# Attention scores in tiles of 32 queries, four heads and 96 keys, in place of 64 queries, two heads and 128 keys

## The chip, the cores and the metric

The kernel runs on one core of a Trainium2 chip. The metric is the device time of one execution in microseconds (us), the median of several runs.

## What is computed

One block of a macaron network on x of shape 8 batches x 512 tokens x 256 channels: half a feed-forward layer (layer norm, ternary weights), windowed attention, and the same half feed-forward layer again. The change lies in the attention alone. It has 16 query heads and 4 key heads of 128 channels, so 4 query heads share a key head, and a query sees itself and the 64 tokens before it:

```python
q = _rope(q); k = _rope(k)                 # NQ, NKV, HD = 16, 4, 128
k = jnp.repeat(k, rep, axis=1); v = jnp.repeat(v, rep, axis=1)
scores = jnp.einsum('bhqd,bhkd->bhqk', q, k) / np.sqrt(HD)
allowed = (j <= i) & (i - j <= WINDOW)     # WINDOW = 64
scores = jnp.where(allowed[None, None], scores, -jnp.inf)
weights = jax.nn.softmax(scores, axis=-1)
out = jnp.einsum('bhqk,bhkd->bhqd', weights, v)
out = out.transpose(0, 2, 1, 3).reshape(b, s, NQ * HD)
return out @ Wo + bo
```

## The kernel before

The order of the work is written out by hand: one table of step names for each engine (TENSOR, VECTOR, SCALAR, GPSIMD, SYNC), with a row for the first batch, the middle ones and the last. `program` turns a table into a list of steps, and every engine runs its list from front to back; semaphores tie the lists together. A step's letter says what it is: Q and K project a head and apply the rotary embedding, V the values, S the scores, T the transposed probabilities, W the weighted values, O the output projection; YT, FO and XT are feed-forward and layer-norm work.

Attention goes by units: a batch has 16 of them, one for each key head g and block t of 128 queries, 128 units in all. A unit passes through these steps:

- ACT copies the mask into a bank of PSUM (`mask_bank`, L1110 and L1114), so that the score matmuls add to it.
- PE computes the scores (`scores`, L655): 4 matmuls in float32, each with 128 stationary columns (2 heads x 64 queries, from q_s) and 128 moving columns (keys, from k_s). The chip's program holds each of them as 2 weight loads and 2 matmul instructions, so there are 8 of each for a unit.
- DVE takes the row maxima (`max_of`, L875), ACT the exponentials and their sums (`exp_of`, L1094, 4 instructions), DVE the inverse sums (L881), and POOL scales the probabilities (`normalize_probs`, L1215).
- PE transposes the probabilities (`transpose_probs`, L716, 4 instructions); ACT copies them out rounded to float32r (L1126), and DVE keeps the remainder (L893).
- PE multiplies them with the values (`values`, L639, output heads_p, 6 matmuls with 256 moving columns); ACT and DVE copy the heads out (L1120, L887); PE projects them (`project`, L639, output attn_p, 12 matmuls).

All matmuls other than scores and transposes are products of float32r pairs (high x high, high x low, low x high) and share line L639. The queries lie in q_s as [chunk of 64 queries, head, query], written by DVE (`rope_products`, L920) and completed by POOL (`rope_add`, L1226). In heads_p a matmul writes 4 runs of 64 columns (one for each head), since the order there is [head, chunk, query]; in attn_p it writes one run of 256.

Of the kernel before, what the change touches and what calls it, by code (L numbers as in the profile page):

```python
# [32 lines left out]
BF16 = mybir.dt.bfloat16  # L33
# [14 lines left out]
CHUNK = WINDOW  # L48
BLOCKS = SEQ // P
# [118 lines left out]
        gamma0i scale0n scale1n half0i bias0n bias1n w1i ascale0n ascale1n w3i w6i w8i K0n Q0n  # L168
        Q1n Q2n Q3n
# [127 lines left out]
def block_kernel(nc, x, x_transposed, wq, wk, wv, wo, ffn_wT, columns, rows, rope_tables, mask, ident, out):  # L297
# [3 lines left out]
    with ExitStack() as ctx:  # L301
# [19 lines left out]
        q_s = [sb(f"q_s{i}", [P, SEQ // CHUNK, GROUP, CHUNK]) for i in range(NKV)]  # L321
# [27 lines left out]
        mask_s = sb("mask_s", [P, 2, P], BF16)  # L349
# [52 lines left out]
        exp_ready = sem("exp_ready")  # L402
        inv_ready = sem("inv_ready")
# [108 lines left out]
        def as_roped(x, ap):  # L512

            return ap.rearrange("p (c q) -> p c q", q=CHUNK) if x[0] == "Q" else ap

# [15 lines left out]
        def transposed(x):  # L531

            return ("XT" if x[0][0] == "a" else "YT" + x[0][-1], *x[1:])

# [95 lines left out]
        def _(pe):  # L630
# [12 lines left out]
            def scores(x):  # L643
                u, (g, t), b = unit(x), group_block(x), x[2]
                if t == 0:

                    pe.wait_ge(rope_added, ROPED["Q", GROUP * g + GROUP - 1, b] + 1)

                pe.wait_ge(mask_ready, u + 1)
                dst = scores_p[x[1] % 2]  # L650
                for cc in range(2):
                    c = 2 * t + cc
                    w0 = CHUNK * max(c - 1, 0)
                    for pair in range(2):
                        mm = nc.tensor.matmul(dst[:, 2 * cc + pair, :], q_s[g][:, c, 2 * pair:2 * pair + 2, :],  # L655
                                              k_s[:, g, w0:w0 + P], start=False, stop=True,
                                              skip_group_check=True)
                mm.then_inc(scores_ready, 1)
# [32 lines left out]
            def values(x):  # L691
# [7 lines left out]
                def window(cc):  # L699
                    c = 2 * t + cc  # L700
                    src, at = (v_s, max(c - 1, 0) // 2) if c == 0 or c % 2 else (v_odd, c // 2 - 1)
                    return (heads_p[:, :, cc, :], lambda s: src[:, s, at, g * HD:(g + 1) * HD],
# [9 lines left out]
            def transpose_probs(x):  # L712

                pe.wait_ge(probs_ready, unit(x) + 1)
                for k in range(4):
                    mm = nc.tensor.transpose(probsT_p[:, k, :], probs[:, x[1] % 2, k, :], identf[:, :])  # L716
# [148 lines left out]
        def _(dve):  # L865
# [6 lines left out]
            def max_of(x):  # L872
                i = x[1] % 2
                dve.wait_ge(scores_ready, unit(x) + 1)
                nc.vector.tensor_reduce(neg_max[:, i, :], scores_p[i][:, :, :], AX.X, ALU.max,  # L875
# [200 lines left out]
        def _(act):  # L1076
# [10 lines left out]
            def exp_of(x):  # L1087
# [5 lines left out]
                for k in range(4):  # L1093
                    ins = nc.scalar.activation(probs[:, i, k, :], scores_p[i][:, k, :], ACT.Exp,  # L1094
# [3 lines left out]
            def mask_bank(x):  # L1098
# [9 lines left out]
                bank = scores_p[x[1] % 2][:, :, :]  # L1108
                if group_block(x)[1] == 0:
                    nc.scalar.activation(bank.rearrange("p (c k) n -> p c k n", c=2),  # L1110
                                         mask_s[:, :, :].unsqueeze(2).to_broadcast([P, 2, 2, P]),
                                         ACT.Copy).then_inc(mask_ready, 1)
                else:
                    nc.scalar.activation(bank, mask_s[:, 1:2, :].to_broadcast([P, 4, P]), ACT.Copy).then_inc(mask_ready, 1)  # L1114
# [74 lines left out]
        def _(pool):  # L1189
# [22 lines left out]
            def normalize_probs(x):  # L1212
                i = x[1] % 2
                pool.wait_ge(inv_ready, unit(x) + 1)
                nc.gpsimd.tensor_tensor(probs[:, i, :, :], probs[:, i, :, :],  # L1215
                                        inv_sum[:, i, :].unsqueeze(2).to_broadcast([P, 4, P]),
# [56 lines left out]

            def residual(x):
# [13 lines left out]
            for x in POOL_STEPS:  # L1288
                {"probs": normalize_probs, "scale1": scale_of, "scale2": scale_of, "scale3": scale_of, "ascale": scale_of,
                 "K": rope_add, "Q": rope_add, "bias1": bias_residual, "bias2": bias_residual, "bias3": bias_residual,  # L1290
                 "residual": residual, "half": halve_bias, "gamma": halve_gamma,
# [3 lines left out]
def constants():  # L1295
# [10 lines left out]
    q = np.arange(P)[:, None] % CHUNK  # L1306
    key = np.arange(P)[None, :]

    windowed = (key - CHUNK <= q) & (q - (key - CHUNK) <= WINDOW)
    causal = key <= q  # L1310
    mask = np.stack([causal, windowed], axis=1)
# [37 lines left out]
```

## Time and profile before

| | us |
|---|---|
| median of 3 runs (800.24 to 801.41) | 800.35 |
| the profiled execution | 801.87 |
| its span, first to last instruction | 800.0 |
| PE busy (matmuls) | 784.6 (98%) |
| DVE busy | 641.6 (80%) |
| ACT busy | 493.6 (62%) |
| POOL busy | 486.6 (61%) |
| mean granted TensorE clock | 0.992 of full speed |

PE is the TensorE matmul, PEld its weight load, DVE VectorE, ACT ScalarE, POOL GpSimd, SP SyncE. Busy time is the time in which an instruction of the engine is under way. Matmuls overlap: one of 275 ns can start 111 ns after the one before it, so the time that a group of matmuls costs is read from when it starts and when the next group starts, not from the duration of one.

### The profile page before, as it was taken

The page shows a single profiled execution, that of the slowest core. Times are in us where ns is not written, and L with a number is a line of the kernel's source. Part 1 is how long each engine was busy: PE and PEld are TensorE (multiplying, and loading weights), DVE is VectorE, ACT ScalarE, POOL GpSimd, SP SyncE. Part 2 cuts the span into 40 slices and gives each one's busy share as a digit, 9 for nine tenths or more (in the row PEclk, how much of TensorE's full clock was granted, in tenths as well). Part 3 has the DMA queues.
Part 4 walks back from the last instruction along what each step waited for, and adds up shares of the span by engine and source line. Part 5 has one row for each costly group of instructions (what it writes and reads, how often), then busy time and mean ns, then how long its engine had stood idle before and what let it go on. Part 6 is the DMA issues. An engine that isn't in the chain of part 4 may idle for free.

```text
span 800.0 us, 16143 instructions
## 1 busy us (share of the span) xinstructions
PE 784.6 (98%) x5658; PEld 733.1 (92%) x5658; DVE 641.6 (80%) x1325; ACT 493.6 (62%) x1595; POOL 486.6 (61%) x469
## 2 busy tenths in 40 slices
PE   6999999999999999999999999999999999999997
PEld 5788999999999999999999999999999999999996
DVE  4788977988779886898778887798877988687756
ACT  3166565766747576566657657476665757655673
POOL 3569744777357764478546775477645766446443
PEclk7999999999999999999999999999999999999999
DMA  8292415333243422524244242533324342243400
GB/s 295 46 232 56 105 41 142 83 80 93 53 120 93 119 54 53 153 58 121 53 95 117 58 115 51 135 80 87 86 55 119 93 123 50 58 101 75 112 14 27
DMA packets 54353, 74.08 MB, mean 93 GB/s; under 512 B 7168, under 2 KB 30208, under 8 KB 54272
## 3 DMA queue, kind: packets, MB, share of 16 engines
q1 hardware_dynamic: 53712, 72.71, 37.0%
q8 instruction: 45, 0.74, 0.4%
q10 hardware_dynamic: 560, 0.34, 0.2%
q14 instruction: 36, 0.29, 0.1%
HBM read 14.30 MB, written 4.19 MB: 23 GB/s over the span
## 4 chain that ended last, share of the span: by engine, by line
PE 91%; DVE 3%; ACT 2%; issue 1%; POOL 1%; DMA 1%; ACTq 0%; POOLq 0%; DVEq 0%
PE job_p L639 32%; PE attn_p L639 22%; PE scores_p L655 13%; PE heads_p L639 11%; PE probsT_p L716 6%; PE job_p L811 4%; PE job_p L789 2%; ACT probs L1094 1%; DMA columns_s<-columns 1%; PE job_p L802 1%; ACT headsT L1120 0%; POOL q_s L1226 0%; DVE neg_max L875 0%; PE heads_p L855 0%; DVE q_s L920 0%
## 5 line engine op out<-in xcount | busy, mean ns | idle before, releaser
L1094 ACT ACTIVATE probs<-scores_p,neg_max 128x128 f32<-128x128 f32 x512 | 181.2, 378 | 60.3 <-DVE neg_max L875 60.2
L1215 POOL TENSOR_TENSOR probs<-probs,inv_sum 128x512 f32<-128x512 f32 x128 | 134.1, 1048 | 129.5 <-DVE inv_sum L881 129.5
L639 PE MATMUL attn_p<-wo_s,headsT 128*128 128x256 f32 x1536 | 208.9, 286 | 1.4 <-ACT headsT L1120 1.4
L639 PE MATMUL job_p<-xnT,wq_s 128*128 128x512 f32 x768 | 206.0, 403 | 0.7 <-DVE q_s L920 0.4
L639 PEld LDWEIGHTS attn_p<-wo_s,headsT 128*128 128x128 f32 x1536 | 196.2, 191 | 7.1 <-ACT headsT L1120 2.0
L1226 POOL TENSOR_TENSOR q_s<-q_s,rope_swap 128x512 f32<-128x512 f32 x128 | 164.6, 1293 | 42.3 <-DMA rope_swap<-rope_sin 41.9
L1120 ACT ACTIVATE headsT<-heads_p,columns_s 128x512 fp32r<-128x512 f32 x128 | 88.7, 693 | 123.2 <-PE heads_p L639 122.7
L639 PEld LDWEIGHTS job_p<-xnT,wq_s 128*128 128x128 f32 x768 | 135.7, 189 | 25.9 <-DVE q_s L920 1.3
L655 PE MATMUL scores_p<-k_s,q_s 128*128 128x128 f32 x1024 | 135.1, 275 | 0.0
L909 DVE SCALAR_TENSOR_TENSOR rope_sin<-job_p,columns_s,rope_t 128x512 f32<-128x512 f32 x160 | 119.2, 745 | 18.3 <-PE job_p L639 17.6
L655 PEld LDWEIGHTS scores_p<-k_s,q_s 128*128 128x128 f32 x1024 | 126.7, 192 | 2.5 <-POOL q_s L1226 0.2
L875 DVE TENSOR_REDUCE neg_max<-scores_p 128x4 f32<-128x512 f32 x128 | 87.4, 683 | 44.1 <-PE scores_p L655 44.0
L887 DVE SCALAR_TENSOR_TENSOR headsT<-heads_p,columns_s,headsT 128x512 fp32r<-128x512 f32 x128 | 94.8, 741 | 29.3 <-ACT headsT L1120 28.9
L1094 ACT ACTIVATION_READ_ACCUMULATOR probs<-scores_p,neg_max 128x1 f32 x512 | 111.0, 217 | 0.0
L893 DVE TENSOR_TENSOR probsT<-probsT_p,probsT 128x512 fp32r<-128x512 f32 x128 | 86.9, 679 | 15.5 <-ACT probsT L1126 15.4
L1126 ACT ACTIVATE probsT<-probsT_p 128x512 fp32r<-128x512 f32 x128 | 76.8, 600 | 33.3 <-PE probsT_p L716 32.9
L920 DVE SCALAR_TENSOR_TENSOR q_s<-job_p,columns_s,rope_t 128x512 f32<-128x512 f32 x128 | 95.0, 742 | 0.0
L639 PE MATMUL heads_p<-probsT,v_s 128*128 128x256 f32 x480 | 90.8, 284 | 0.0
L716 PE MATMUL probsT_p<-identf,probs 128*128 128x128 f32 x512 | 77.0, 273 | 1.5 <-POOL probs L1215 1.4
L639 PEld LDWEIGHTS heads_p<-probsT,v_s 128*128 128x128 f32 x480 | 73.6, 191 | 0.1
L1226 POOL TENSOR_TENSOR k_s<-k_s,rope_swap 128x512 f32<-128x512 f32 x32 | 41.4, 1293 | 43.1 <-DMA rope_swap<-rope_sin 42.9
L639 PE MATMUL heads_p<-probsT,v_odd 128*128 128x256 f32 x288 | 66.3, 285 | 0.3 <-DVE probsT L893 0.2
(91 smaller groups left out, 1000.1 us busy)
## 6 DMA issues: line engine op xcount, KB each, us to landing
rope_swap<-rope_sin SPq DMA_DIRECT2D x320, 128.0 KB, 2.4
v_odd<-v_s SPq DMA_DIRECT2D x64, 192.0 KB, 3.2
x_in<-x SPq DMA_DIRECT2D x15, 256.0 KB, 3.2
out<-x_res SPq DMA_DIRECT2D x15, 256.0 KB, 2.5
x_tr<-x_transposed SPq DMA_DIRECT2D x7, 512.0 KB, 5.1
q_s<-wq SPq DMA_DIRECT2D x3, 512.0 KB, 10.2
q_s<-wo SPq DMA_DIRECT2D x2, 512.0 KB, 10.1
x_res<-wo SPq DMA_DIRECT2D x2, 512.0 KB, 6.1
```

What stands on the lines that cost most here:

```text
L639: mm = nc.tensor.matmul(dst, a(p), b(q), start=clears and i == 0, stop=len(pairs) == 1, skip_group_check=True)
L655: mm = nc.tensor.matmul(dst[:, 2 * cc + pair, :], q_s[g][:, c, 2 * pair:2 * pair + 2, :], k_s[:, g, w0:w0 + P], start=False, stop=True, sk ...
L716: mm = nc.tensor.transpose(probsT_p[:, k, :], probs[:, x[1] % 2, k, :], identf[:, :])
L875: nc.vector.tensor_reduce(neg_max[:, i, :], scores_p[i][:, :, :], AX.X, ALU.max, negate=True).then_inc(max_ready, 1)
L887: nc.vector.scalar_tensor_tensor(out=flat_heads(headsT[:, 1]), in0=flat_heads(heads_p[:, :]), scalar=bv_s[:, g:g + 1], in1=flat_heads(head ...
L893: nc.vector.tensor_tensor(probsT[:, 1, :, :], probsT_p[:, :, :].rearrange("p (c a) n -> p c (a n)", c=2), probsT[:, 0, :, :].bitcast(F32), ...
L909: nc.vector.scalar_tensor_tensor(out=rope_sin[:, r, :], in0=bank[:, :], scalar=bias, in1=sin_t, op0=ALU.add, op1=ALU.mult).then_inc(rope_s ...
L920: nc.vector.scalar_tensor_tensor(out=roped(x), in0=as_roped(x, bank[:, :]), scalar=bias, in1=as_roped(x, cos_t), op0=ALU.add, op1=ALU.mult ...
L1094: ins = nc.scalar.activation(probs[:, i, k, :], scores_p[i][:, k, :], ACT.Exp, bias=neg_max[:, i, k:k + 1], accum_out=row_sum[:, i, k:k + 1])
L1120: nc.scalar.activation(flat_heads(headsT[:, 0]), flat_heads(heads_p[:, :]), ACT.Identity, bias=bv_s[:, g:g + 1]).then_inc(heads_hi, 1)
L1215: nc.gpsimd.tensor_tensor(probs[:, i, :, :], probs[:, i, :, :], inv_sum[:, i, :].unsqueeze(2).to_broadcast([P, 4, P]), ALU.mult).then_inc( ...
L1226: nc.gpsimd.tensor_tensor(roped(x), roped(x), as_roped(x, rope_swap[:, r, :]), ALU.add).then_inc(rope_added, 1)
```

## The change

The unit of work stays (128 queries of 4 heads), and so do the tables of steps but for one. A score matmul now takes 32 queries of all 4 heads as its 128 stationary columns, and only the 96 keys that these 32 queries can see as its moving columns (32 and 64 at the start of the sequence). The bank of scores holds 4 x 96 columns; mask, maxima, exponentials and scaling work on these. The queries lie in q_s as [chunk of 32, head, query], so DVE and POOL write them in runs of 32. The transposes still take 128 columns: of each pair of matmuls, the first takes its own 96 probabilities and 32 zeros behind them (`pad`, a new step of POOL, writes these zeros once), the second the zeros and its own 96 (`probs_window`). The rows that come out are then [32 queries, head], so the matmuls of `values` write heads_p in 8 runs of 32 columns.

```diff
 CHUNK = WINDOW
+SUB = P // GROUP
+REACH = SUB + WINDOW
 BLOCKS = SEQ // P
...
     "prologue": """
-        gamma0i scale0n scale1n half0i bias0n bias1n w1i ascale0n ascale1n w3i w6i w8i K0n Q0n
-        Q1n Q2n Q3n
+        gamma0i scale0n scale1n half0i bias0n bias1n w1i ascale0n ascale1n w3i w6i pad0i w8i K0n
+        Q0n Q1n Q2n Q3n
     """,
...
         lnT = sb("lnT", [P, 2, 2, EC, 2 * P], F32R)
-        q_s = [sb(f"q_s{i}", [P, SEQ // CHUNK, GROUP, CHUNK]) for i in range(NKV)]
+        q_s = [sb(f"q_s{i}", [P, SEQ // SUB, GROUP, SUB]) for i in range(NKV)]
         k_s = sb("k_s", [P, NKV, SEQ])
...
         half_b, bo_t = rows_s[:, 0, :], rows_s[:, 1, :]
-        mask_s = sb("mask_s", [P, 2, P], BF16)
+        mask_s = sb("mask_s", [P, 4, REACH], BF16)
         identf = sb("identf", [P, P])
...
         exp_ready = sem("exp_ready")
+        padded = sem("padded")
         inv_ready = sem("inv_ready")
...
         def as_roped(x, ap):
-            return ap.rearrange("p (c q) -> p c q", q=CHUNK) if x[0] == "Q" else ap
+            return ap.rearrange("p (c q) -> p c q", q=SUB) if x[0] == "Q" else ap
...
             return ("XT" if x[0][0] == "a" else "YT" + x[0][-1], *x[1:])
+        def probs_window(x, k):
+            row = probs[:, x[1] % 2, 2 * (k // 2):2 * (k // 2) + 2, :].rearrange("p k n -> p (k n)")
+            at = 0 if k % 2 == 0 else P if group_block(x)[1] == 0 and k == 1 else REACH
+            return row[:, at:at + P]
...
                 pe.wait_ge(mask_ready, u + 1)
                 dst = scores_p[x[1] % 2]
-                for cc in range(2):
-                    c = 2 * t + cc
-                    w0 = CHUNK * max(c - 1, 0)
-                    for pair in range(2):
-                        mm = nc.tensor.matmul(dst[:, 2 * cc + pair, :], q_s[g][:, c, 2 * pair:2 * pair + 2, :],
-                                              k_s[:, g, w0:w0 + P], start=False, stop=True,
-                                              skip_group_check=True)
+                for k in range(4):
+                    at = 4 * t + k
+                    keys = (SUB * (at - 2), REACH) if at > 1 else (0, SUB * (at + 1))
+                    mm = nc.tensor.matmul(dst[:, k, 0:keys[1]], q_s[g][:, at, :, :], k_s[:, g, keys[0]:sum(keys)],
+                                          start=False, stop=True, skip_group_check=True)
                 mm.then_inc(scores_ready, 1)
...
                 def window(cc):
                     src, at = (v_s, max(c - 1, 0) // 2) if c == 0 or c % 2 else (v_odd, c // 2 - 1)
-                    return (heads_p[:, :, cc, :], lambda s: src[:, s, at, g * HD:(g + 1) * HD],
+                    return (heads_p[:, :, cc, :].rearrange("p h (a q) -> p a h q", q=SUB), lambda s: src[:, s, at, g * HD:(g + 1) * HD],
                             lambda s: probsT[:, s, cc, :])
...
             def transpose_probs(x):
+                if unit(x) == 0:
+                    pe.wait_ge(padded, 1)
                 pe.wait_ge(probs_ready, unit(x) + 1)
                 for k in range(4):
-                    mm = nc.tensor.transpose(probsT_p[:, k, :], probs[:, x[1] % 2, k, :], identf[:, :])
+                    mm = nc.tensor.transpose(probsT_p[:, k, :], probs_window(x, k), identf[:, :])
                 mm.then_inc(probsT_ready, 1)
...
             def max_of(x):
                 dve.wait_ge(scores_ready, unit(x) + 1)
-                nc.vector.tensor_reduce(neg_max[:, i, :], scores_p[i][:, :, :], AX.X, ALU.max,
+                nc.vector.tensor_reduce(neg_max[:, i, :], scores_p[i][:, :, 0:REACH], AX.X, ALU.max,
                                         negate=True).then_inc(max_ready, 1)
...
                     wait_split(act, 6)
                 for k in range(4):
-                    ins = nc.scalar.activation(probs[:, i, k, :], scores_p[i][:, k, :], ACT.Exp,
+                    ins = nc.scalar.activation(probs[:, i, k, 0:REACH], scores_p[i][:, k, 0:REACH], ACT.Exp,
                                                bias=neg_max[:, i, k:k + 1], accum_out=row_sum[:, i, k:k + 1])
...
                     act.wait_ge(exp_ready, u - 1)
-                bank = scores_p[x[1] % 2][:, :, :]
-                if group_block(x)[1] == 0:
-                    nc.scalar.activation(bank.rearrange("p (c k) n -> p c k n", c=2),
-                                         mask_s[:, :, :].unsqueeze(2).to_broadcast([P, 2, 2, P]),
-                                         ACT.Copy).then_inc(mask_ready, 1)
-                else:
-                    nc.scalar.activation(bank, mask_s[:, 1:2, :].to_broadcast([P, 4, P]), ACT.Copy).then_inc(mask_ready, 1)
+                kinds = mask_s[:, :, :] if group_block(x)[1] == 0 else mask_s[:, 3:4, :].to_broadcast([P, 4, REACH])
+                nc.scalar.activation(scores_p[x[1] % 2][:, :, 0:REACH], kinds, ACT.Copy).then_inc(mask_ready, 1)
...
             def normalize_probs(x):
                 pool.wait_ge(inv_ready, unit(x) + 1)
-                nc.gpsimd.tensor_tensor(probs[:, i, :, :], probs[:, i, :, :],
-                                        inv_sum[:, i, :].unsqueeze(2).to_broadcast([P, 4, P]),
+                nc.gpsimd.tensor_tensor(probs[:, i, :, 0:REACH], probs[:, i, :, 0:REACH],
+                                        inv_sum[:, i, :].unsqueeze(2).to_broadcast([P, 4, REACH]),
                                         ALU.mult).then_inc(probs_ready, 1)
...
                 pool.wait_ge(rows_in, 16)
                 nc.gpsimd.tensor_scalar(half_b, half_b, 0.5, None, ALU.mult).then_inc(bias_ready, 1)
+            def pad(_):
+                wait_split(pool, 6)
+                nc.gpsimd.memset(probs[:, :, :, REACH:P], 0.0).then_inc(padded, 1)
...
                  "K": rope_add, "Q": rope_add, "bias1": bias_residual, "bias2": bias_residual, "bias3": bias_residual,
-                 "residual": residual, "half": halve_bias, "gamma": halve_gamma,
+                 "residual": residual, "half": halve_bias, "pad": pad, "gamma": halve_gamma,
                  "offset": mean_offset, "center": center, "w": split_low}[x[0]](x)
...
     sinT = (np.concatenate([np.sin(angles), -np.sin(angles)]) * scale).astype(np.float32)
-    q = np.arange(P)[:, None] % CHUNK
-    key = np.arange(P)[None, :]
-    windowed = (key - CHUNK <= q) & (q - (key - CHUNK) <= WINDOW)
-    causal = key <= q
-    mask = np.stack([causal, windowed], axis=1)
+    q = np.arange(P)[:, None] % SUB
+    key = np.arange(REACH)[None, :]
+    windowed = (key >= q) & (key <= q + WINDOW)
+    mask = np.stack([key <= q, key <= q + SUB, windowed, windowed], axis=1)
     return cosT, sinT, np.where(mask, 0.0, MASKED), np.eye(P)
```

The tables set the order, and it moves at one step only. PE, the first scores of the program and what follows, before (scores_p are the scores, probsT_p the transposed probabilities, heads_p the weighted values, job_p the projections):

```order
L655 MATMUL scores_p<-k_s,q_s 128x128 x8
L639 MATMUL job_p<-xnT,wq_s 128x512 x6
L639 MATMUL job_p<-wv_s,xnT 128x256 x12
L716 MATMUL probsT_p<-identf,probs 128x128 x4
L639 MATMUL job_p<-xnT,wq_s 128x512 x6
L639 MATMUL heads_p<-probsT,v_s 128x4x64 x6
```

And with the change:

```order
L666 MATMUL scores_p<-k_s,q_s 128x32
L666 MATMUL scores_p<-k_s,q_s 128x64
L666 MATMUL scores_p<-k_s,q_s 128x96 x6
L649 MATMUL job_p<-xnT,wq_s 128x512 x6
L649 MATMUL job_p<-wv_s,xnT 128x256 x12
L728 MATMUL probsT_p<-identf,probs 128x128 x4
L649 MATMUL job_p<-xnT,wq_s 128x512 x6
L649 MATMUL heads_p<-probsT,v_s 128x2x4x32 x6
```

The same steps stand in the same order, with as many matmuls (these rows count two units of scores); the moving columns of the scores and the shape of the output heads_p are what differs.

POOL, in the prologue, before (the L1197 rows split weights into two parts, the L1226 rows end the rotary embedding):

```order
L1197 TENSOR_TENSOR wk_s<-q_s,wk_s 128x2x384
L1197 TENSOR_TENSOR wq_s<-probs,wq_s 128x2x512
L1197 TENSOR_TENSOR wq_s<-q_s,wq_s 128x2x512
L1226 TENSOR_TENSOR k_s<-k_s,rope_swap 128x512
L1226 TENSOR_TENSOR q_s<-q_s,rope_swap 128x8x64 x4
```

And with the change:

```order
L1204 TENSOR_TENSOR wk_s<-q_s,wk_s 128x2x384
L1204 TENSOR_TENSOR wq_s<-probs,wq_s 128x2x512
L1284 MEMSET probs 128x8x32
L1204 TENSOR_TENSOR wq_s<-q_s,wq_s 128x2x512
L1233 TENSOR_TENSOR k_s<-k_s,rope_swap 128x512
L1233 TENSOR_TENSOR q_s<-q_s,rope_swap 128x16x32 x4
```

The zeros are written after the weights that were staged in probs are split, ahead of the last split and of the first rotary sums.

## Rows read from the trace of the kernel before

**Rows 1.** The page: busy time of each engine, and the chain's shares by line.

```profile
PE 784.6 (98%) x5658; PEld 733.1 (92%) x5658; DVE 641.6 (80%) x1325; ACT 493.6 (62%) x1595; POOL 486.6 (61%) x469
...
PE job_p L639 32%; PE attn_p L639 22%; PE scores_p L655 13%; PE heads_p L639 11%; PE probsT_p L716 6%; PE job_p L811 4%; PE job_p L789 2%; ACT probs L1094 1%; DMA columns_s<-columns 1%; PE job_p L802 1%; ACT headsT L1120 0%; POOL q_s L1226 0%; DVE neg_max L875 0%; PE heads_p L855 0%; DVE q_s L920 0%
```

**Rows 2.** Busy time by stretch: length, busy us (instructions) by engine, clock, DMA.

```profile
3.00:8.00 5.00, 3.30 (x17) 2.90 (x16) 2.48 (x12) 1.47 (x4) 0.00 (x0) 1.00 0.93 272
350.00:450.00 100.00, 100.00 (x739) 94.52 (x738) 82.86 (x174) 64.30 (x211) 63.38 (x61) 1.00 0.36 88
750.00:800.00 50.00, 43.83 (x333) 40.43 (x331) 34.11 (x75) 30.15 (x105) 23.03 (x24) 0.97 0.21 55
```

**Rows 3.** Chain of waits, 741 to 745: start us, us, group of PE.

```profile
741.27 0.89 PE scores_p L655 x8
742.16 1.44 PE attn_p L639 x12
743.60 0.72 PE heads_p L639 x6
744.32 0.44 PE probsT_p L716 x4
```

**Rows 4.** Groups of PE and PEld by shape: busy us, mean ns, idle before.

```profile
L655 PE MATMUL scores_p<-k_s,q_s 128*128 128x128 f32 x1024 | 135.1, 275 | 0.0
L655 PEld LDWEIGHTS scores_p<-k_s,q_s 128*128 128x128 f32 x1024 | 126.7, 192 | 2.5 <-POOL q_s L1226 0.2
L639 PE MATMUL heads_p<-probsT,v_s 128*128 128x256 f32 x480 | 90.8, 284 | 0.0
L716 PEld LDWEIGHTS probsT_p<-identf,probs 128*128 128x128 f32 x512 | 59.6, 140 | 4.9 <-POOL probs L1215 2.5
L639 PE MATMUL heads_p<-probsT,v_odd 128*128 128x256 f32 x288 | 66.3, 285 | 0.3 <-DVE probsT L893 0.2
```

**Rows 5.** Timeline of the prologue, PEld, then PE: start us, us, group.

```profile
6.49 0.30 PEld L820 LDWEIGHTS probsT_p<-thr,y 128*128 128x128 f32 x2 [1.12 <-issue]
6.71 0.30 PEld L855 LDWEIGHTS heads_p<-identf 128*128 128x128 f32 x2
...
23.68 1.88 PE L845 MATMUL scores_p<-identf 128*128 128x512 f32 x4
25.40 1.28 PE L855 MATMUL heads_p<-identf 128*128 128x128 f32 x10
```

**Rows 6.** Groups of ACT, DVE and POOL by shape: busy us, mean ns.

```profile
L1094 ACT ACTIVATE probs<-scores_p,neg_max 128x128 f32<-128x128 f32 x512 | 181.2, 378 | 60.3 <-DVE neg_max L875 60.2
L1226 POOL TENSOR_TENSOR q_s<-q_s,rope_swap 128x512 f32<-128x512 f32 x128 | 164.6, 1293 | 42.3 <-DMA rope_swap<-rope_sin 41.9
L1215 POOL TENSOR_TENSOR probs<-probs,inv_sum 128x512 f32<-128x512 f32 x128 | 134.1, 1048 | 129.5 <-DVE inv_sum L881 129.5
L875 DVE TENSOR_REDUCE neg_max<-scores_p 128x4 f32<-128x512 f32 x128 | 87.4, 683 | 44.1 <-PE scores_p L655 44.0
L1114 ACT ACTIVATE scores_p<-mask_s 128x512 f32<-128x512 bf16 x96 | 57.5, 605 | 0.5
L1226 POOL TENSOR_TENSOR k_s<-k_s,rope_swap 128x512 f32<-128x512 f32 x32 | 41.4, 1293 | 43.1 <-DMA rope_swap<-rope_sin 42.9
```

**Rows 7.** Who waited for whom, PE: us in total, times, longest.

```profile
PE probsT_p L716 <- POOL probs L1215: 1.4, 2, 1.0
PE attn_p L639 <- ACT headsT L1120: 1.4, 3, 0.8
```

**Rows 8.** Chain of waits in the first batch and in the last.

```profile
60.54 1.01 POOL probs L1215
...
781.36 0.51 DVE neg_max L875
...
781.88 1.50 ACT probs L1094 x8
```

**Rows 9.** Timeline of POOL in the prologue.

```profile
36.87 1.28 POOL L1226 TENSOR_TENSOR k_s<-k_s,rope_swap 128x512 f32<-128x512 f32 x1 [0.41 <-DMA rope_swap<-rope_sin]
```

## Prediction

> **What bounds the kernel now.** Read the page first: PE is busy 98% of the span, DVE 80%, ACT 62%, POOL 61%, and nearly the whole chain of waits is PE's; scores have 13% of it, projections, values and transposes most of the rest [rows 1]. Then the stretches: from 350 to 450 us PE is busy 100.00 of 100 at full clock, while DVE has 17 us to spare and ACT and POOL over 35; only the last 50 us leave PE 6 us idle [rows 2]. So between start and end nothing but what PE itself issues sets the time. What its groups cost stands in the chain, where each piece of PE ends as the next begins: 8 score matmuls 0.89 us (0.111 each), 12 projections 1.44 (0.120), 6 value products 0.72 (0.120), 4 transposes 0.44 (0.110) [rows 3]. The question is thus what a score matmul costs with 96 moving columns.
>
> **The score matmuls.** There were 1024 instructions with 128 columns [rows 4]. There will be 1024 again, since 4 matmuls a unit stay 4: in the 32 units with t = 0, 64 instructions take 32 columns and 64 take 64; the other 896 take 96. Each has a weight load of 128 columns, as before. Two things could set the 0.111. One is the stream of columns: a float32 matmul with 512 columns takes (25.40 - 23.68) / 4 = 0.43 us, or 0.84 ns a column [rows 5], so 128 columns are 0.107 us, just under what is seen. The other is the load. In the prologue two float32 matmuls with a single moving column are each preceded by a load; the loads start at 6.49, about 6.60, and the next one at 6.71, so 0.11 us apart though there is nothing to stream [rows 5], at full clock in that stretch [rows 2]. Loads of scores also last longer than those of the transposes, 192 against 140 ns with the same 128 x 128 tile [rows 4], which fits a load that keeps the array's input busy about twice as long. So at 128 columns stream and load are nearly equal, and the change shortens the stream (0.081 us at 96 columns) and leaves the load. I take the load as the bound: the score term hardly moves.
>
> Two rules of the Trainium skill differ here. "TensorE: Matmul & The Clock Gate", section on LDWEIGHTS, has a load cost its column count over 1.2 ns, whatever the matmul streams; an estimate from that, 107 ns for 128 columns, gives 1024 x 4 ns, 4 us at most; the one-column row agrees with it. The same page's section on the back-to-back issue gap lets an isolated matmul's gap follow its columns; that rule would give the first rival below.
>
> How much is left of 0.111? At the upper end nothing: if the next load starts only once the previous matmul has its weights, 0.111 stays, and the term is 0. At the lower end the two loads at 6.49 and 6.71 allow 0.105, since each time is rounded to 0.01: 1024 x 0.006 = 6 us less. Between them I take the transposes' 0.110 and the one-column loads' 0.110 for about 0.109 to 0.110, 2 ns less each: **-2.0 us**.
>
> **The shorter steps on ACT, DVE and POOL.** A quarter of the width goes. POOL's scaling took 1048 ns for 512 columns; in proportion, 262 ns is the most it can lose, and I take 0.24 us. The maximum took 683 ns: at most 171, I take 0.14. An exponential loses 32 columns; the mask copy's 605 ns for 512 is at most 1.18 ns a column, so 38 ns at most, I take 0.03, four times 0.12 [rows 6]. From scores to probabilities a unit gains 0.5 us of latency. In the middle that gains nothing, because PE does not wait there [rows 2]; 128 units x 0.24, 0.14 and 0.12 us only add idle time on these engines. It counts where PE waits for this chain: transposes waited for POOL 1.4 us in two places, and projections for ACT 1.4 us in three [rows 7]. The first batch's chain holds POOL's scaling (1.01 us at 60.54) just ahead of PE, so 0.24 us comes off there, and no more, since rotary sums precede it on POOL. At the end, the maximum at 781.36 and the exponentials at 781.88 (1.50 us) lie on the chain [rows 8]: 0.14 + 0.12. Some 0.7 us more may come off the other short waits of these two stretches, if nothing else is late there. Lower end 0.4 us, upper end 2.0 (four places at the full 0.5); I take **-1.2 us**.
>
> **What is added.** The zeros: one POOL instruction of 256 elements a partition, ahead of the first rotary sums. No such instruction is in the trace; below, it costs nothing, above, half of the scaling of 512 (0.52 us, rows 6). Behind it POOL waited 0.41 us for a transfer anyway [rows 9], and PE's new wait for the zeros comes with the first transposes, over 10 us later: 0. Without that cover it would be 0.1 us. The queries in runs of 32: POOL's sum took 1293 ns both into q_s in runs of 64 and into k_s in one run [rows 6], so runs cost nothing that can be seen, and DVE and POOL have room [rows 2]: 0. The values' output in 8 runs in place of 4: 4 runs cost 0.120 and one run (projections) 0.120 [rows 3], so 3 breaks are lost in the rounding, under 2 ns, and 4 more are under 3 ns: at most 2 us over 768 instructions (480 + 288, rows 4), below 0 nothing is to be had; I take 0. "Advanced Engine Details and Errata" of the Trainium skill, section on PSUM cachelines, says that a non-contiguous pattern slows matmuls significantly; these rows show none of it at runs of 64.
>
> **Sum.** -2.0 - 1.2 = -3.2 us. The profiled execution took 801.87 (span 800.0 and 1.87 around it), so it would take 798.7. The median of the runs shown, 800.35, lies 1.5 below it; less 3.2 that is **797.1**. The case spans -0.4 - 0 to -2.0 - 6.0, with these ends together unlikely: 793.5 to 798.7 is its own range.
>
> **Rivals.**
> - *The stream is the bound after all.* For it: 0.107 of 0.111 is explained by columns alone. Against it: the one-column rows. Then 896 instructions save 0.111 - 0.081 = 0.030 us (26.9), 64 save 0.111 - 0.054 (3.6) and 64 save 0.111 - 0.027 (5.4): -35.9, with the ends -37.1, **763** us. PE would stay the longest: DVE's 641.6 us are far below [rows 1]. This is also what the issue-gap rule would do. 8%.
> - *Nothing moves.* The load's hand-over stays, 0.111 remains, and of the ends only 0.4 us is gained, because rotary transfers and DVE's order set them: **800.0**. For it: between 741 and 745 everything follows PE alone [rows 3]. If the narrower tiles did not reach the instructions, it would look the same. 20%.
> - *Slower: the values' writes.* 768 matmuls write runs of 32 columns; if such a run no longer fills the way into PSUM, each takes longer, and all lie on PE's path. At 11 ns each (what products at 0.120 lie above transposes at 0.109 to 0.110) that is +8.4, in all **805.5**. It decides from 6.3 ns each (4.8 us: 3.2 of gain and 1.6 beyond). Against it: runs of 64 cost nothing. This is also what the cacheline rule would do. 6%.
>
> **How the numbers follow.** My forecast, the load as bound, has 66%. A measurement of this kernel can tell about 0.2% (1.6 us) from no change. Faster than 798.75 are the forecast and the first rival: 74%. Within 0.2%: the second, 20%. Slower: 6%. For 8 in 10 the range takes in the forecast and the case without movement, 793.5 to 800.4; the first and the third rival are left out.
>
> **What would show it.** Right: 8 score matmuls take 0.87 to 0.89 us in the chain, loads of scores still follow each other at 0.11, values stay at 0.72 for 6, PE is still busy throughout from 100 to 750 us, POOL's scaling is near 0.81 us, the maximum near 0.54, and PE's waits in the last 40 us are shorter. Wrong: groups of scores near 0.65 us (stream), values above 0.75 (runs), or new waits of PE for DVE or POOL in the middle.

## The result and the profile after

The changed kernel takes **800.25 us** (median of 20 runs, 798.99 to 802.52); the kernel before, run in turn with it, 802.07 (20 runs). The ratio is 0.9979, 95% interval 0.997 to 0.9988: 0.2% faster, 1.7 us, with 1.0 to 2.4 us in the interval. The forecast was a gain of 3.2 us. The profiled execution took 799.18 us (span 797.4; 801.87 and 800.0 before).

From the page: the busy time of each engine, and the chain's shares by line, to be read beside [rows 1].

```profile
PE 782.2 (98%) x5658; PEld 731.4 (92%) x5658; DVE 624.6 (78%) x1325; ACT 468.2 (59%) x1595; POOL 459.6 (58%) x470
...
PE job_p L649 32%; PE attn_p L649 23%; PE scores_p L666 13%; PE heads_p L649 11%; PE probsT_p L728 7%; PE job_p L823 4%; PE job_p L801 2%; DMA columns_s<-columns 1%; PE job_p L814 1%; POOL q_s L1233 0%; DVE q_s L932 0%; PE heads_p L867 0%; ACT probs L1106 0%; DVE parts L998 0%; POOL probs L1222 0%
```

ACT lost 25 us of work, POOL 27 and DVE 17; PE lost 2.4 and stays at 98%, and scores keep 13% of the chain. The groups by shape (busy us, mean ns of one | idle before) show that the narrower tiles reached every instruction; they answer to [rows 4, 6].

```profile
L666 PE MATMUL scores_p<-k_s,q_s 128*128 128x96 f32 x896 | 119.0, 273 | 0.0
L666 PEld LDWEIGHTS scores_p<-k_s,q_s 128*128 128x128 f32 x1024 | 126.7, 192 | 2.5 <-POOL q_s L1233 0.2
L1106 ACT ACTIVATE probs<-scores_p,neg_max 128x96 f32<-128x96 f32 x512 | 168.0, 352 | 53.4 <-DVE neg_max L887 53.4
L1222 POOL TENSOR_TENSOR probs<-probs,inv_sum 128x384 f32<-128x384 f32 x128 | 107.2, 838 | 140.8 <-DVE inv_sum L893 140.8
L887 DVE TENSOR_REDUCE neg_max<-scores_p 128x4 f32<-128x384 f32 x128 | 70.2, 549 | 48.1 <-PE scores_p L666 47.2
L1284 POOL MEMSET probs<- 128x256 f32 x1 | 0.3, 312 | 0.1
```

The weight loads of the scores are what they were: 1024, 126.7 us, 192 ns each. Now the chain of waits in the middle, against [rows 3]: start, length, group.

```profile
739.48 0.86 PE scores_p L666 x8
740.34 1.46 PE attn_p L649 x12
741.80 0.72 PE heads_p L649 x6
742.52 0.44 PE probsT_p L728 x4
```

Here a trap lies. The 8 scores seem to have won 0.03 us (0.89 before), 3.8 us over 128 units. But the projections behind them went from 1.44 to 1.46: the two pieces together are 2.32 us after and 2.33 before. A piece of this view ends where the group's last matmul ends, and that end is modelled from the matmul's length; a shorter last matmul hands its share to the next group. When the next group *starts* did not move. So the distance between starts is what counts, and for a whole stage it is read from the timeline of PE (start, length, group): the first key projection, and then the first output projection of unit 16, of unit 118 and of unit 127, the last. Before:

```profile
31.39 0.50 PE L639 MATMUL job_p<-xnT,wk_s 128*128 128x512 f32 x1
...
153.76 0.37 PE L639 MATMUL attn_p<-wo_s,headsT 128*128 128x256 f32 x1
...
758.00 0.40 PE L639 MATMUL attn_p<-wo_s,headsT 128*128 128x256 f32 x2
...
790.40 0.86 PE L639 MATMUL attn_p<-wo_s,headsT 128*128 128x256 f32 x5 [0.78 <-ACT headsT L1120]
```

After:

```profile
30.65 0.74 PE L649 MATMUL job_p<-xnT,wk_s 128*128 128x512 f32 x2
...
151.89 0.36 PE L649 MATMUL attn_p<-wo_s,headsT 128*128 128x256 f32 x1
...
756.21 0.40 PE L649 MATMUL attn_p<-wo_s,headsT 128*128 128x256 f32 x2
...
787.79 0.86 PE L649 MATMUL attn_p<-wo_s,headsT 128*128 128x256 f32 x5 [0.78 <-ACT headsT L1127]
```

The differences make the stages, with all kernels of the study in one table (profiled executions, us):

| kernel | before the first key projection | first batch, to unit 16 | units 16 to 118 | units 118 to 127 | rest |
|---|---|---|---|---|---|
| before | 31.39 | 122.37 | 604.24 | 32.40 | 9.59 |
| after | 30.65 | 121.24 | 604.32 | 31.58 | 9.59 |
| after, repeated (e9) | 31.12 | 121.21 | 604.33 | 31.54 | 9.59 |
| e1, 1 moving column | 30.69 | 121.60 | 604.08 | 31.53 | 9.58 |
| e2, 64 stationary columns | 30.79 | 122.90 | 613.13 | 31.81 | 9.59 |
| e3, both | 30.99 | 119.87 | 589.26 | 31.17 | 9.58 |
| e4, 160 moving columns | 30.85 | 123.87 | 623.47 | 32.33 | 9.89 |
| e5, vector steps 128 wide | 30.84 | 122.12 | 604.40 | 32.42 | 9.74 |
| e6, only POOL 96 | 30.74 | 122.58 | 604.40 | 32.32 | 9.88 |
| e7, only DVE 96 | 31.61 | 122.27 | 604.40 | 32.07 | 9.58 |
| e8, only ACT 96 | 30.71 | 121.97 | 604.33 | 31.98 | 9.59 |
| e10, other order on POOL | 30.82 | 121.08 | 604.33 | 31.56 | 9.60 |
| e11, only POOL 128 | 31.91 | 121.90 | 604.31 | 31.84 | 9.59 |

The first column belongs to no kernel: the same kernel has 30.65 and 31.12, and e11, whose steps differ from it only behind that point, 31.91. So of the 2.6 us between the two spans, the 0.74 in that column can't be put down to the change. The rest is: units 16 to 118, three quarters of the time, **+0.08**, nothing; the first batch **-1.13**; the last units **-0.82**; together -1.87, in line with the 1.7 of the runs.

What gave way at the ends is in the waits (us in total, times, longest) and in the chain of the last batch, against [rows 7, 8]. Before, the list of PE's waits also held these two, both in the first batch:

```profile
PE job_p L639 <- DVE q_s L920: 0.4, 1, 0.4
PE heads_p L639 <- DVE probsT L893: 0.2, 1, 0.2
```

After, PE's waits, and the chain:

```profile
PE attn_p L649 <- ACT headsT L1127: 1.5, 3, 0.8
PE probsT_p L728 <- POOL probs L1222: 0.7, 1, 0.7
PE job_p L649 <- DVE v_s L938: 0.5, 1, 0.5
```

```profile
778.98 0.37 DVE neg_max L887
...
779.37 1.40 ACT probs L1106 x8
```

In the first batch the transposes wait for POOL once in place of twice (0.7 for 1.4 us), the waits for DVE's q_s (0.4) and probsT (0.2) are gone, and one of 0.5 us for DVE's v_s has come in their place. In the last batch the maximum on the chain is 0.37 (0.51 before), the exponentials 1.40 (1.50). PE's own list shows no gain there (ACT's headsT 1.5 for 1.4), but the waits of its weight loads do, from 756 us on before (the first two lines) and from 754 on after (the last):

```profile
PEld heads_p L639 <- DVE probsT L893: 0.5, 2, 0.3
PEld probsT_p L716 <- POOL probs L1215: 0.5, 2, 0.2
...
PEld heads_p L649 <- DVE probsT L905: 0.2, 1, 0.2
```

The loads no longer wait for POOL's probabilities, and 0.3 us less for DVE's probsT: 0.8 us, of which 0.2 come back in their waits for headsT (2.2 for 2.0).

### The profile page after: what moved, and what is told of

The parts are those of the page before. It is cut to its first block, busy times and chain, and to the rows that moved or that the text cites. A ratio compares the mean times of both kernels' runs of the same rounds, so it can differ in the third digit from the quotient of the medians.

```text
span 797.4 us, 16145 instructions
## 1 busy us (share of the span) xinstructions
PE 782.2 (98%) x5658; PEld 731.4 (92%) x5658; DVE 624.6 (78%) x1325; ACT 468.2 (59%) x1595; POOL 459.6 (58%) x470
## 4 chain that ended last, share of the span: by engine, by line
PE 93%; DVE 3%; issue 1%; POOL 1%; DMA 1%; ACT 1%; ACTq 0%; POOLq 0%; DVEq 0%
PE job_p L649 32%; PE attn_p L649 23%; PE scores_p L666 13%; PE heads_p L649 11%; PE probsT_p L728 7%; PE job_p L823 4%; PE job_p L801 2%; DMA columns_s<-columns 1%; PE job_p L814 1%; POOL q_s L1233 0%; DVE q_s L932 0%; PE heads_p L867 0%; ACT probs L1106 0%; DVE parts L998 0%; POOL probs L1222 0%
## 5 line engine op out<-in xcount | busy, mean ns | idle before, releaser
L1106 ACT ACTIVATE probs<-scores_p,neg_max 128x96 f32<-128x96 f32 x512 | 168.0, 352 | 53.4 <-DVE neg_max L887 53.4
L1233 POOL TENSOR_TENSOR q_s<-q_s,rope_swap 128x512 f32<-128x512 f32 x128 | 164.2, 1291 | 47.8 <-DMA rope_swap<-rope_sin 47.5
L1222 POOL TENSOR_TENSOR probs<-probs,inv_sum 128x384 f32<-128x384 f32 x128 | 107.2, 838 | 140.8 <-DVE inv_sum L893 140.8
L666 PE MATMUL scores_p<-k_s,q_s 128*128 128x96 f32 (+2 forms) x1024 | 131.6, 272 | 0.0
L666 PEld LDWEIGHTS scores_p<-k_s,q_s 128*128 128x128 f32 x1024 | 126.7, 192 | 2.5 <-POOL q_s L1233 0.2
L887 DVE TENSOR_REDUCE neg_max<-scores_p 128x4 f32<-128x384 f32 x128 | 70.2, 549 | 48.1 <-PE scores_p L666 47.2
```

The lines of the kernel that those rows point to most:

```text
L666: mm = nc.tensor.matmul(dst[:, k, 0:keys[1]], q_s[g][:, at, :, :], k_s[:, g, keys[0]:sum(keys)], start=False, stop=True, skip_group_check= ...
L1106: ins = nc.scalar.activation(probs[:, i, k, 0:REACH], scores_p[i][:, k, 0:REACH], ACT.Exp, bias=neg_max[:, i, k:k + 1], accum_out=row_sum[ ...
L1222: nc.gpsimd.tensor_tensor(probs[:, i, :, 0:REACH], probs[:, i, :, 0:REACH], inv_sum[:, i, :].unsqueeze(2).to_broadcast([P, 4, REACH]), ALU ...
L1233: nc.gpsimd.tensor_tensor(roped(x), roped(x), as_roped(x, rope_swap[:, r, :]), ALU.add).then_inc(rope_added, 1)
```

## The experiments

**The theory**, formed from the above: the load of 128 stationary columns alone sets 0.111 us for a score matmul, so the middle can gain nothing by narrower moving tiles; the whole gain comes from the shorter steps of ACT, DVE and POOL in the first and last batch. **Rivals**: the load still leaves a nanosecond or two, or the instructions' issue sets 0.111 whatever the load; and of the ends, one step alone gives the gain.

### What sets a score matmul: e1 to e4

One profiled run each, beside one run of the kernel before at 801.99 us.

**e1_col1**: one moving column in each score matmul.

```diff
-mm = nc.tensor.matmul(dst[:, k, 0:keys[1]], q_s[g][:, at, :, :], k_s[:, g, keys[0]:sum(keys)],
+mm = nc.tensor.matmul(dst[:, k, 0:1], q_s[g][:, at, :, :], k_s[:, g, keys[0]:keys[0] + 1],
```

> The changed kernel, but each score matmul moves one key in place of 96 (32, 64): the scores of all other keys are left out. Theory (the weight load sets the pace of the scores): nothing changes; the first loads of a group of 8 scores and of the next group stay 0.89 us apart, 0.111 each, and the time stays within 1.5 us of the changed kernel's 799 to 800. Rival 1 (the stream of columns still has a part, a nanosecond or two for each instruction, as the prediction had it): 0.105 to 0.109 each, 2 to 6 us less. Rival 2 (stream alone): near 0.03 each, 700 to 720 us.

799.27 us (span 797.5); units 16 to 118 take 604.08 for 604.32. The weight loads (timeline of PEld: start, length of the group, group), first after, then e1:

```profile
385.73 0.97 PEld L666 LDWEIGHTS scores_p<-k_s,q_s 128*128 128x128 f32 x8
386.62 0.90 PEld L649 LDWEIGHTS attn_p<-wo_s,headsT 128*128 128x128 f32 x7
```

```profile
386.06 0.97 PEld L666 LDWEIGHTS scores_p<-k_s,q_s 128*128 128x128 f32 x8
386.95 0.19 PEld L649 LDWEIGHTS attn_p<-wo_s,headsT 128*128 128x128 f32 x1
```

And before:

```profile
387.56 0.97 PEld L655 LDWEIGHTS scores_p<-k_s,q_s 128*128 128x128 f32 x8
388.45 1.49 PEld L639 LDWEIGHTS attn_p<-wo_s,headsT 128*128 128x128 f32 x12
```

In all three the 8 loads hold their place for 0.89 us until the next group's first load, 0.111 each. With 128, 96 or 1 moving column the pace is the same: nothing of the stream is left on the path, and no 2 ns either.

**e2_stat64**: half the stationary columns (2 of the 4 heads), 96 moving ones as in the change.

```diff
-mm = nc.tensor.matmul(dst[:, k, 0:keys[1]], q_s[g][:, at, :, :], k_s[:, g, keys[0]:sum(keys)],
+mm = nc.tensor.matmul(dst[0:2 * SUB, k, 0:keys[1]], q_s[g][:, at, 0:2, :], k_s[:, g, keys[0]:sum(keys)],
```

> The changed kernel with 64 stationary columns (two of the four heads) in each score matmul: the scores of the two other heads are left out. Theory (load, and its length goes by the stationary columns): the load falls to about half, 0.055 to 0.06, so the stream of 96 columns becomes the bound, 0.081 to 0.084 each, 0.65 to 0.67 for 8: 1024 x 0.028 = 28 us less, 770 to 773. Rival (a floor for each pair of load and matmul, whatever its size, by issue): 0.111 stays, 799 to 800.

810.1 us (span 808.2): slower, not faster; the expected time was missed by some 38 us. The groups of PEld and PE, and then the timeline of PE, say why.

```profile
L666 PEld LDWEIGHTS scores_p<-k_s,q_s 128*64 128x64 f32 x1024 | 84.7, 136 | 26.0 <-issue 18.2 <-ACT scores_p L1121 2.6 <-POOL k_s L1233 1.1
```

```profile
385.09 1.64 PE L649 MATMUL job_p<-xnT,wq_s 128*128 128x512 f32 x6
386.66 0.87 PE L666 MATMUL scores_p<-k_s,q_s 128*64 128x96 f32 x8
387.46 0.74 PE L649 MATMUL attn_p<-wo_s,headsT 128*128 128x256 f32 x4
```

Within the group the expectation held: the second matmul starts 0.133 us after the first and the six behind it 0.082 apart, which is the stream of 96 columns (96 x 0.84 ns = 0.081). But around the group there are gaps. The loads of scores have 26.0 us of idle time ahead of them (2.5 after), (26.0 - 2.5) / 128 = 0.18 us a unit on entering, some of it under matmuls that are still under way. The last score matmul starts at 387.28 and the next projection at 387.46, 0.09 more than its turn. A unit wins 8 x 0.029 = 0.23 us in the group; since the table has (613.13 - 604.32) / 102 = +0.086 us a unit, it pays 0.32 in all for going from 128 to 64 stationary columns and back. "TensorEngine Tiling (Array Packing)" of the Trainium skill, section Key Properties, says that a change of tiling mode drains the TensorE; the gaps in this trace agree, with 0.32 us for a pair of changes, though no run here separates a drain from another cost of the narrower load.

**e3_stat64_col1**: both edits, 64 stationary columns and one moving column.

```diff
-mm = nc.tensor.matmul(dst[:, k, 0:keys[1]], q_s[g][:, at, :, :], k_s[:, g, keys[0]:sum(keys)],
+mm = nc.tensor.matmul(dst[0:2 * SUB, k, 0:1], q_s[g][:, at, 0:2, :], k_s[:, g, keys[0]:keys[0] + 1],
```

> 64 stationary columns and one moving key: two heads and all other keys are left out of the scores. Theory (load): with no stream the load of 64 columns alone is seen, 0.055 to 0.06 each, 0.44 to 0.48 for 8: 1024 x 0.053 = 54 us less, 744 to 750, unless another engine becomes the bound in between. Rival (issue floor for each pair): 0.111 each, 799 to 800.

782.75 us (span 780.9), 16.6 below e1 by the span; the time expected was lower. By the loads a unit should win 8 x 0.053 = 0.42 us, and by the table it wins (604.08 - 589.26) / 102 = 0.145: the missing 0.28 is about what e2 pays for the two changes. The timeline of PEld:

```profile
385.26 0.54 PEld L666 LDWEIGHTS scores_p<-k_s,q_s 128*64 128x64 f32 x8 [0.36 <-issue]
385.82 0.30 PEld L649 LDWEIGHTS attn_p<-wo_s,headsT 128*128 128x128 f32 x2
```

A load of this form lasts 137 ns, so the 8th starts 0.54 - 0.137 = 0.40 us after the first: 0.058 each, for 0.111 with 128 columns and the same single moving column. So the pace is set by the stationary columns, and issue sets no floor at 0.111. The rival of issue falls. "TensorE: Matmul & The Clock Gate" of the Trainium skill, section on LDWEIGHTS, has a load's time follow its columns alone; an estimate by its 1.2 columns a ns is 107 ns for 128 and 53 for 64, and the measured 111 and 58 are each 4 to 5 ns above.

**e4_col160**: 160 moving columns, 128 stationary ones (the group's 4 outputs overlap).

```diff
-mm = nc.tensor.matmul(dst[:, k, 0:keys[1]], q_s[g][:, at, :, :], k_s[:, g, keys[0]:sum(keys)],
+first = min(keys[0], SEQ - 160)
+flat = dst[:, :, :].rearrange("p k n -> p (k n)")
+mm = nc.tensor.matmul(flat[:, P * min(k, 2):P * min(k, 2) + 160], q_s[g][:, at, :, :], k_s[:, g, first:first + 160],
```

> 128 stationary columns and 160 moving keys, some of them written over the neighbouring tile's scores, so the scores are not the reference's. Theory (the longer of load and stream): 160 columns at 0.84 ns and a few ns more are 0.134 to 0.138 us, above the load's 0.111: 1.07 to 1.10 for 8, 1024 x 0.025 = 26 us more, 824 to 828. Rival (load and stream follow each other, and a shorter stream was lost to something else): 0.111 + 0.054 = 0.165 each, 850 to 856.

822.2 us (span 820.4). The timeline of PE:

```profile
391.41 1.25 PE L668 MATMUL scores_p<-k_s,q_s 128*128 128x160 f32 x8
```

A matmul of this form lasts 0.30 us, so the 8th starts 0.95 after the first: 0.136 each, within 2 ns of 160 x 0.84, the stream by the price that the prediction took from [rows 5]. The stage says the same: per unit (623.47 - 604.32) / 102 = 0.188 us, or 0.0235 for each of 8 above the 0.111. Load and stream one after the other would have given 0.165: the longer of the two counts, not their sum. So both bounds of the prediction are real, 0.111 for the load and 0.107 for 128 columns streamed, and the load was already the longer one before the change.

### Where the 1.9 us come from: e5 to e11

The second set, e5, e6, e9 and e10, ran in 5 rounds, the kernel before at 801.73 (33 runs); the third, e7, e8 and e11, in 3 rounds, the kernel before at 801.82 (25 runs).

**e5_all128**: the change with its vector steps widened again; the score matmuls keep 32 queries and 96 keys. The mask's last 32 columns of each tile are masked, so the result stays.

```diff
-nc.vector.tensor_reduce(neg_max[:, i, :], scores_p[i][:, :, 0:REACH], AX.X, ALU.max,
+nc.vector.tensor_reduce(neg_max[:, i, :], scores_p[i][:, :, :], AX.X, ALU.max,
...
-ins = nc.scalar.activation(probs[:, i, k, 0:REACH], scores_p[i][:, k, 0:REACH], ACT.Exp,
+ins = nc.scalar.activation(probs[:, i, k, :], scores_p[i][:, k, :], ACT.Exp,
...
+wide = mask_s[:, 3 * REACH:].unsqueeze(1).to_broadcast([P, 4, P])
...
+    nc.scalar.activation(bank[:, :, :], wide, ACT.Copy).then_inc(mask_ready, 1)
...
-nc.gpsimd.tensor_tensor(probs[:, i, :, 0:REACH], probs[:, i, :, 0:REACH],
-                        inv_sum[:, i, :].unsqueeze(2).to_broadcast([P, 4, REACH]),
+nc.gpsimd.tensor_tensor(probs[:, i, :, :], probs[:, i, :, :],
+                        inv_sum[:, i, :].unsqueeze(2).to_broadcast([P, 4, P]),
```

> The changed kernel with 128 columns again in the mask, the maxima, the exponentials and the scaling of the probabilities (the 32 further columns are masked); the score matmuls keep their 96. Theory (the whole gain is the shorter chain from scores to probabilities in the first and the last batch): the gain is gone, ratio to the kernel before 0.999 to 1.001, and the wait of the transposes for POOL in the first batch is back at 1.3 to 1.4 us in two places. Rival (the narrower score matmuls or the order of heads carry the gain): ratio 0.997 to 0.9985 as for the changed kernel.

801.57 us, ratio to before 0.9998 (0.9989 to 1.0007). The gain is gone, and the wait is back in two places, at 1.2 us for the 1.3 to 1.4 expected (waits of PE):

```profile
PE probsT_p L728 <- POOL probs L1229: 1.2, 2, 0.8
```

So the new matmuls, the queries in runs of 32, the values' runs of 32 and the zeros, taken together, cost and bring nothing that can be measured; all of the gain is in the widths of ACT, DVE and POOL.

**e9_after**: the changed kernel again, with no edit, as the measure for this set.

> The changed kernel once more, beside the others on the same chip: ratio 0.997 to 0.9988 as measured.

800.11 us, 0.9982 (0.9973 to 0.9991); its stages repeat those of after within 0.04, but for the first column.

**e6_pool96**: e5 without its hunk of POOL, which stays 96 wide.

```diff
-nc.gpsimd.tensor_tensor(probs[:, i, :, :], probs[:, i, :, :],
-                        inv_sum[:, i, :].unsqueeze(2).to_broadcast([P, 4, P]),
+nc.gpsimd.tensor_tensor(probs[:, i, :, 0:REACH], probs[:, i, :, 0:REACH],
+                        inv_sum[:, i, :].unsqueeze(2).to_broadcast([P, 4, REACH]),
```

> Only POOL's scaling is 96 wide; mask, maxima and exponentials are 128 wide. Theory: POOL's 0.21 us a unit (1048 to 838 ns) are the largest part of the shorter chain and sit on the first batch's path, so some 0.5 to 0.9 us of the gain is here, ratio 0.9985 to 0.9995. Rival (the gain comes from DVE's and ACT's part in the last batch): ratio 0.9995 to 1.0005.

801.49 us, 0.9995 (0.9986 to 1.0004): no gain that can be told. The last units give 0.08 of 0.82. The first batch is 0.2 longer than before in this profile, since a rotary transfer came later there; what POOL alone is worth in the first batch is thus inconclusive.

**e7_max96**: e5 without its hunk of DVE, so only the maximum is 96 wide.

```diff
-nc.vector.tensor_reduce(neg_max[:, i, :], scores_p[i][:, :, :], AX.X, ALU.max,
+nc.vector.tensor_reduce(neg_max[:, i, :], scores_p[i][:, :, 0:REACH], AX.X, ALU.max,
```

> Of the shorter steps only the maxima are 96 wide; mask, exponentials and POOL's scaling are 128 wide. Reckoned from PE's first key projection to the end, where the changed kernel gains 1.9 us, the kernel with all of them 128 wide 0.1 the other way. Theory (the chain's steps add up where PE waits): 0.13 us a unit at two or three waits, 0.3 to 0.6 us. Rival (one step alone carries the gain, and it is this one): 1.5 to 1.9.

801.31 us, 0.999 (0.997 to 1.001); last units -0.33, and -0.28 from the first key projection to the end, at the lower edge of what was expected.

**e8_act96**: the change with maximum and scaling 128 wide; mask copies and exponentials stay 96 wide.

```diff
-nc.vector.tensor_reduce(neg_max[:, i, :], scores_p[i][:, :, 0:REACH], AX.X, ALU.max,
+nc.vector.tensor_reduce(neg_max[:, i, :], scores_p[i][:, :, :], AX.X, ALU.max,
...
-nc.gpsimd.tensor_tensor(probs[:, i, :, 0:REACH], probs[:, i, :, 0:REACH],
-                        inv_sum[:, i, :].unsqueeze(2).to_broadcast([P, 4, REACH]),
+nc.gpsimd.tensor_tensor(probs[:, i, :, :], probs[:, i, :, :],
+                        inv_sum[:, i, :].unsqueeze(2).to_broadcast([P, 4, P]),
```

> Only mask and exponentials are 96 wide (the 32 further columns that the maxima read hold constants of 0 and 1, and those that POOL scales hold zeros). Theory (steps add up): 0.10 us for four exponentials and 0.1 for the mask, 0.2 to 0.6 us from the first key projection to the end. Rival (this step alone): 1.5 to 1.9.

800.78 us, 0.9984 (0.9965 to 1.0004); last units -0.42, first batch -0.40, and -0.74 from the first key projection to the end, more than the 0.2 to 0.6 expected.

**e11_pool128**: the change with the scaling alone 128 wide.

```diff
-nc.gpsimd.tensor_tensor(probs[:, i, :, 0:REACH], probs[:, i, :, 0:REACH],
-                        inv_sum[:, i, :].unsqueeze(2).to_broadcast([P, 4, REACH]),
+nc.gpsimd.tensor_tensor(probs[:, i, :, :], probs[:, i, :, :],
+                        inv_sum[:, i, :].unsqueeze(2).to_broadcast([P, 4, P]),
```

> The changed kernel, but POOL scales 128 columns again. Theory (steps add up, and POOL's is the longest of them, 0.21 us): 0.8 to 1.3 us of the 1.9 from the first key projection to the end stay. Rival (POOL's part is worth nothing, as the run with POOL alone seems to say): 1.7 to 1.9 stay.

800.98 us, 0.9979 (0.996 to 0.9999); first batch -0.47, last units -0.56, together 1.0 of the 1.9 us.

In the last units the three shares of one engine alone, -0.08 (POOL), -0.33 (DVE) and -0.42 (ACT), add up to -0.83, against -0.82 for all three. They don't add so exactly in every order: by e11, DVE and ACT together give -0.56, where -0.33 and -0.42 make -0.75, so POOL's share is 0.08 taken first and 0.26 taken last. No single step gives the gain; that rival falls. By the runs alone no two of e6, e7, e8 and e11 can be told apart, nor e7, e8 and e11 from the changed kernel, as their intervals overlap: the shares rest on one profile each. In the first batch the arrival of transfers shifts a profile by 0.3 us or more: how the 1.1 us there divide stays open.

**e10_pool_order**: the changed kernel with the one scaling that PE still waits for moved ahead of two rotary sums on POOL.

```diff
-        w7f probs0c probs1c K1c Q4c Q5c Q6c probs2c Q7c w9f K2c probs3c w10f Q8c
+        w7f probs0c probs1c K1c Q4c probs2c Q5c Q6c Q7c w9f K2c probs3c w10f Q8c
```

> The changed kernel with one step moved in POOL's list of the first batch: the scaling of unit 2 ahead of the rotary sums of heads 5 and 6, which wait for transfers. Theory (what is left to gain lies in these waits of PE, not in its own work): the 1.0 us that PE loses ahead of the transposes at 60.18 falls to 0.3 or less, 0.5 to 1.0 us less than the changed kernel, ratio to the kernel before 0.9965 to 0.9975. Rival (the later rotary sums take the place of the wait: scores or DVE's rotary products wait for them instead): no less than the changed kernel.

799.83 us, 0.9976 (0.9967 to 0.9984). After, the timeline of PE has the transposes late:

```profile
60.18 0.66 PE L728 MATMUL probsT_p<-identf,probs 128*128 128x128 f32 x4 [0.68 <-POOL probs L1222]
```

In e10 they follow at once, and the list runs ahead to the scores:

```profile
58.83 0.85 PE L649 MATMUL job_p<-xnT,wq_s 128*128 128x512 f32 x3
59.52 0.60 PE L728 MATMUL probsT_p<-identf,probs 128*128 128x128 f32 x4
```

The 0.68 us go, but the scores behind now wait for POOL's q_s (timeline of PEld, e10):

```profile
61.62 0.97 PEld L666 LDWEIGHTS scores_p<-k_s,q_s 128*128 128x128 f32 x8 [0.54 <-POOL q_s L1233]
```

The first batch ends only 0.13 to 0.16 us earlier. A wait removed there is mostly a wait moved on; 799.83 can't be told from 800.11, and the 0.5 to 1.0 us expected did not come.

## Why the prediction was right and wrong, point by point

- **What bounds the kernel**: right. PE's own instructions set the middle; 27 us less work on POOL and 25 on ACT changed units 16 to 118 by +0.08 us.
- **The load as the bound of a score matmul**: right in mechanism (e1, e3, e4), wrong in size, and this is the step that failed. The term "-2.0 us", 2 ns for each of 1024, measured 0. It rested on two prices that say nothing on this load: the transposes' 0.110, whose loads are a shorter kind (140 against 192 ns, [rows 4]), and two loads at times rounded to 0.01 us, 0.11 apart. The pace was 0.111 with 128, 96 and 1 moving columns. The rows allowed this reading: its own upper end, "0.111 stays, and the term is 0", was the true value.
- **The ends, -1.2 us**: right in kind, too small: -1.13 in the first batch and -0.82 in the last units. The single steps came out as taken: scaling 1048 to 838 ns (0.21 for 0.24), maximum 683 to 549 (0.134 for 0.14), an exponential 378 to 352 (0.026 for 0.03). The places were too few: the 0.24 in the first batch should have been counted with DVE and ACT ahead of it, as the waits for q_s and probsT that went away suggest, and e8 and e11 with them, though one profile each leaves 0.3 us of doubt there; and the last 10 units meet these steps more than once, as the waits of the weight loads show.
- **Zeros, queries in runs of 32**: 0, right. The zeros took POOL 0.31 us and PE does not wait for them; POOL's sum into q_s takes 1291 ns for 1293.
- **The values in runs of 32**: 0, right: 0.72 us for 6 in the chain, 284 ns each, as before. The slower rival falls, and of the two readings weighed there the row's stands, not the cacheline rule of "Advanced Engine Details and Errata" of the Trainium skill, section on PSUM cachelines: runs of 32 cost no more than runs of 64.
- **The stream as the bound** (763 us): falls with e1 and the middle at +0.08. **Nothing moves** (800.0): right on the scores, wrong on the ends. That 800.25 lies next to its 800.0 is luck: its gain was 0.4 us from 800.35, and the gain measured is 1.8 from a median that is 1.7 higher.
- **The level**: the sum was set against a median of 3 runs, 800.35; the median of 20 is 802.07. Of the 3.15 us between forecast and result 1.7 are this, and 1.4 the sum (3.2 of gain forecast, 1.8 between the two medians). In the sum, 2.0 too much for the scores and some 0.7 too little for the ends partly cancel, which is luck. The time lies inside the range given, at its upper edge, and the gain of 0.21% lies just at the 0.2% called what a measurement can tell, with the interval on both sides of it.
- **What would show it**: "8 score matmuls take 0.87 to 0.89 in the chain" was a poor test. It read 0.86, and nothing was won. Loads at 0.111, values at 0.72, scaling 0.84 and maximum 0.55 were as said. PE's waits at the end were not shorter in its own list (1.5 for 1.4 ahead of the projections); they were in that of its weight loads.

## What to carry to other kernels

In these runs a float32 matmul that loads new weights cost the longer of its load (0.111 us for 128 stationary columns, 0.058 for 64) and its stream (0.84 ns for each moving column); before narrowing the moving side, read the pace of the loads, and if they already follow each other without a gap, count 0. Measure a saving on TensorE from start to start over a whole stage: pieces of a chain end at modelled ends, and can show a gain that the next group gives back. Where PE is full in the middle, shorter steps on other engines pay only at the ends, where one must walk through every place that waits, since the shares of the engines add there, though not exactly.

## What the runs showed that was not expected

- Going from 128 stationary columns to 64 and back costs about 0.3 us a pair (0.32 by e2, 0.28 by e3), more than 8 matmuls gain from the shorter load: 810.1 us in e2 for 799.18 after.
- The loads follow each other at 0.058 us with 64 columns and at 0.111 with 128, so nearly in proportion, with no floor of issue seen down to 0.058.
- The same kernel starts its first key projection at 30.65 or 31.12 us, so spans of two profiles differ by half a microsecond where no work differs.
